# Up layer of a routed feed-forward: second product of one group of eight tokens and first product of the next in one step of four 64x64 tiles

**Trace summary.** One profiled execution on the slowest core, in us unless ns is written; L12 is line 12 of the kernel. 1 busy time (PEld: TensorE's weight loads), 2 busy tenths in 40 slices (PEclk: granted clock), 3 DMA queues, 4 the chain that ended last, 5 costly groups with the idle time before them and its releaser, 6 DMA issues.

```text
span 1463.4 us, 48695 instructions
## 1 busy us (share of the span) xinstructions
PE 1343.1 (92%) x15442; PEld 1068.7 (73%) x15442; DVE 1092.0 (75%) x4099; ACT 1089.5 (74%) x3126; POOL 757.2 (52%) x2380
## 2 busy tenths in 40 slices
PE   6899999999999999999999999999999999998554
PEld 5677777777777777777777777777777777776454
DVE  1357878687878878787887878788786878878543
ACT  2457887887888687787869778787877878786732
POOL 3114556464645546464655646465564647455443
PEclk9899999999999999999999999999999999999756
DMA  9100000000000000000000000000000000000000
GB/s 284 22 15 1 17 2 17 9 17 9 10 16 2 17 9 17 9 10 16 2 19 7 17 9 16 11 2 24 2 17 9 17 10 2 17 2 10 2 9 9
DMA packets 18576, 26.04 MB, mean 18 GB/s; under 512 B 2193, under 2 KB 17170, under 8 KB 18066
## 3 DMA queue, kind: packets, MB, share of 16 engines
q1 hardware_dynamic: 18322, 22.93, 5.3%
HBM read 18.73 MB, written 4.19 MB: 16 GB/s over the span
## 4 chain that ended last, share of the span: by engine, by line
PE 74%; ACT 12%; DVE 7%; issue 4%; POOL 0%; DVEq 0%; POOLq 0%; ACTq 0%
ACT hT L609 9%; PE P L710 8%; PE P L678 8%; PE PT L730 6%; PE P L689 6%; PE P L667 5%; PE G L877 5%; PE F L864 4%; PE F L835 4%; PE X L752 4%; PE G L846 4%; PE S L724 4%; PE S L722 3%; PE G L804 3%; PE P L699 2%
## 5 line engine op out<-in xcount | busy, mean ns | idle before, releaser
L336 POOL COPY chosen_up<-experts 32x128 f32 x1024 | 340.0, 332 | 168.5 <-issue 91.2
L350 POOL COPY chosen_dn<-experts 64x64 f32 x1024 | 225.4, 274 | 238.4 <-issue 179.6
L570 ACT ACTIVATE probs<-probs,neg_max 128x128 f32<-128x128 f32 (+1 forms) x512 | 225.9, 445 | 2.4 <-DVE neg_max L983 0.5
L336 ACT COPY chosen_up<-experts 32x128 f32 x512 | 151.3, 295 | 24.6 <-PE G L846 16.6
L983 DVE CUSTOM_DVE_ANT_0 probs<-S,distance 128x128 f32<-128x128 f32 (+1 forms) x512 | 152.0, 352 | 23.4 <-PE S L724 21.5
L730 PE MATMUL PT<-ident,probs 128*128 128x128 f32 x768 | 136.8, 287 | 2.4 <-ACT probsT L577 1.1
L336 DVE COPY chosen_up<-experts 32x128 f32 x512 | 127.7, 249 | 11.3 <-issue 0.5
L609 ACT ACTIVATE hT<-h 64x1024 f32<-64x1024 f32 x64 | 126.6, 1979 | 7.6 <-DVE h L1111 6.2
L1001 DVE TENSOR_TENSOR probs<-probs,rinv 128x768 f32<-128x768 f32 x128 | 126.7, 990 | 4.4
L710 PE MATMUL P<-xnT,wq 128*128 128x256 f32 x512 | 126.2, 396 | 1.5 <-ACT xnT L523 1.5
L678 PE MATMUL P<-ctxT,wk 128*128 128x256 f32 x512 | 124.9, 387 | 1.6 <-ACT fourier L530 1.6
(11 more groups left out here) (130 smaller groups left out, 3006.0 us busy)
## 6 DMA issues: line engine op xcount, KB each, us to landing
x<-in_x SPq DMA_DIRECT2D x16, 256.0 KB, 2.7
ctxT<-in_ctxT SPq DMA_DIRECT2D x16, 256.0 KB, 2.7
out<-x2b SPq DMA_DIRECT2D x16, 256.0 KB, 2.3
experts<-in_experts_up SPq DMA_DIRECT2D x2, 1024.0 KB, 19.2
wk<-in_xWk SPq DMA_DIRECT2D x1, 1024.0 KB
wo<-in_xWo SPq DMA_DIRECT2D x1, 1024.0 KB
wv<-in_xWv SPq DMA_DIRECT2D x1, 1024.0 KB, 7.9
wq<-in_xWq SPq DMA_DIRECT2D x1, 1024.0 KB, 9.5
```

What stands on the lines that cost most here:

```text
L336: last = copy(to[row:row + D1, n * 2 * F1:(n + 1) * 2 * F1], experts_up[k][:, bass.ds(held[g % LOADED, unit], 2 * F1)])
L350: last = copy(dst, src.rearrange("p (m c) -> p m c", m=2))
L570: act.activation(probs[:, e % 4, lo:hi], probs[:, e % 4, lo:hi], ACT.Exp, bias=neg_max[:, e % 4, rt:rt + 1], scale=-1.0, accum_out=rsum[:, ...
```

**Timings so far.**

- time, median of 3 runs: 1468.99 us (1466.58 to 1470.39)
- time of the profiled execution: 1465.3 us
- span in its profile: 1463.4 us
- mean granted TensorE clock: 0.958 of full speed
- TensorE busy: 1343.1 us, 92%
- VectorE busy: 1092.0 us, 75%
- ScalarE busy: 1089.5 us, 74%
- GpSimd busy: 757.2 us, 52%
- `first` (L835), 2048 records: 87.3 us busy
- `second` (L846), 2048 records: 88.4 us busy

**Task.**

```python
def kmoe(x_flat, W_router, A, B, scale, bias, d_in1, d_in2, d_out1, d_out2, top_k):
    logits = x_flat @ W_router.T
    vals, idx = jax.lax.top_k(logits, top_k)
    probs = jax.nn.softmax(vals, axis=-1)
    xs = x_flat.reshape(-1, d_in1, d_in2)
    Ag = A[idx]
    Bg = B[idx]
    Y = jnp.einsum('nkoi,nij,nkpj->nkop', Ag, xs, Bg)
    out = jnp.einsum('nkop,nk->nop', Y, probs).reshape(-1, d_out1 * d_out2)
    return out * scale + bias
...
h = kmoe(x_flat, W_up, A_up, B_up, scale_up, bias_up, D1, D2, F1, F2, TOP_K)   # D1=D2=32, F1=F2=64
h = jax.nn.gelu(h, approximate=False)
y = kmoe(h, W_down, A_down, B_down, scale_down, bias_down, F1, F2, D1, D2, TOP_K)
```

**Change tried.** The steps `first.v` and `second.v` (eight each per batch) are replaced by nine steps `up.v`. Step `up.v` issues, token pair by token pair, the first product of group v on the two diagonal tiles (bank F) and the second product of group v - 1 on the two tiles beside them (bank G, output on the other half of the partitions). `up.0` holds only first products, `up.8` only second ones. To leave the output where it was, the two halves of the input side are exchanged (`own_parts`, `choose_up`, `keep_up`). The operands of the routing-weight spread move from 64 partitions to 128, with the new half zeroed once at the start. ORDER is a new list; DVE, ACT and GpSimd have the same steps in another order. The waits for the experts' slots still count `second_done`.

```diff
-            def first(c, v):
-
-                take_f("first", v, c)
-                if v == 0:
-                    pe.wait_ge(own_act, at(c, 8, 8))
-                    pe.wait_ge(own_dve, at(c, 8, 8))
-                for name in CHOOSERS:
-                    pe.wait_ge(chosen[name][0], at(c, UP_GROUPS, 2 * v + 2))
+                pe.matmul(G[:, 128:384], route_ones[:, :], route_diag[layer][:, :], start=True, stop=True).then_inc(route_spread[layer], 1)
+
+            def up(c, v):
+
+                if v < UP_PAIRS:
+                    take_f("up", v, c)
+                    if v == 0:
+                        pe.wait_ge(own_act, at(c, 8, 8))
+                        pe.wait_ge(own_dve, at(c, 8, 8))
+                    for name in CHOOSERS:
+                        pe.wait_ge(chosen[name][0], at(c, UP_GROUPS, 2 * v + 2))
+                w = v - 1
+                if w >= 0:
+                    take_g("up", v, c)
+                    wait_f(pe, "up", w, c)
                 for p in range(UP_TOK):
-                    m, b = v * UP_TOK + p, (2 * p + 1) * F1
-                    for half in range(2):
-                        rows = slice(half * F1, (half + 1) * F1)
-                        mm = pe.matmul(F[rows, p * F1:(p + 1) * F1], own[rows, m * F1:(m + 1) * F1],
-                                       chosen_up[v % UP_SLOTS][rows, b:b + F1], start=True, stop=True)
-                mm.then_inc(first_done[0], 1)
-
-            def second(c, v):
-                take_g("second", v, c)
-                wait_f(pe, "first", v, c)
-                for p in range(UP_TOK):
-                    a = 2 * p * F1
-                    for half in range(2):
-                        rows = slice(half * F1, (half + 1) * F1)
-                        mm = pe.matmul(G[rows, p * F1:(p + 1) * F1], W_up[v % 2][rows, p * F1:(p + 1) * F1],
-                                       chosen_up[v % UP_SLOTS][rows, a:a + F1], start=True, stop=True)
-                mm.then_inc(second_done[0], 1)
+                    m, a, b, one = v * UP_TOK + p, 2 * p * F1, (2 * p + 1) * F1, slice(p * F1, (p + 1) * F1)
+                    halves = [slice(half * F1, (half + 1) * F1) for half in range(2)]
+                    if v < UP_PAIRS:
+                        for rows in halves:
+                            mm = pe.matmul(F[rows, one], own[rows, m * F1:(m + 1) * F1],
+                                           chosen_up[v % UP_SLOTS][rows, b:b + F1], start=True, stop=True)
+                        if p == UP_TOK - 1:
+                            mm.then_inc(first_done[0], 1)
+                    if w >= 0:
+                        for rows, other in zip(halves, halves[::-1]):
+                            mm = pe.matmul(G[other, one], W_up[w % 2][rows, one],
+                                           chosen_up[w % UP_SLOTS][rows, a:a + F1], start=True, stop=True)
+                        if p == UP_TOK - 1:
+                            mm.then_inc(second_done[0], 1)
...
-            return dst[:, k, il], src[:, half]
+            return dst[:, k, il], src[:, 1 - half]
...
-                row = half * F1 + k * D1
+                row = (1 - half) * F1 + k * D1
...
-route_diag, route_ones = [spare[:, i * SPREAD:(i + 1) * SPREAD] for i in (0, 1)], spare[:, 2 * SPREAD:2 * SPREAD + P]
+route_diag, route_ones = [sb(f"route_diag{i}", [P, SPREAD]) for i in (0, 1)], sb("route_ones", [P, P])
...
-wait_g(act, "second", UP_PAIRS - 1, c)
+wait_g(act, "up", UP_PAIRS, c)
```

The end of the up layer in the list of steps, before and after (@3 is the lag):

```diff
-... second.5@3 keep_out.6@2 choose_act.15@3 root@1 choose_dve.14@3 pre.5@3 first.6@3
-weigh.6@3 turn_b.7@2 second.6@3 choose_dve.15@3 catch_b.7@2 pre.6@3 first.7@3 weigh.7@3 pv.7@2 keep_out.7@2 second.7@3
-pre.7@3 x1.0@1 x1.1@1 ln2_stats.0@1 ...
+... k_keep.1@1 choose_dve.12@3 choose_dve.13@3 up.6@3 choose_dve.14@3 choose_dve.15@3 weigh.6@3 pre.5@3 catch_a.7@2
+keep_out.6@2 turn_b.7@2 catch_b.7@2 choose_act.14@3 choose_act.15@3 up.7@3 weigh.7@3 pre.6@3 pv.7@2 power@1 up.8@3
+x1_bias@2 keep_out.7@2 root@1 x1.0@1 x1.1@1 pre.7@3 gelu@3 ...
```

More of the change, by code:

```diff
@@ L64 @@
 ORDER = """
[L65 to L69, removed]
@@ L70 @@
-weigh.6@3 turn_b.7@2 second.6@3 choose_dve.15@3 catch_b.7@2 pre.6@3 first.7@3 weigh.7@3 pv.7@2 keep_out.7@2 second.7@3
[L71 to L94, removed]
+pv.4@2 mask.6@2 turn_a.5@2 weigh.2@3 pre.1@3 cross.1@1 choose_pool.10@3 product_q@1 load_ctx@1 keep_out.4@2
@@ new lines @@
+choose_dve.8@3 choose_dve.9@3 catch_a.5@2 score.7@2 choose_act.8@3 lane.1@1 up.3@3 exp.6@2 turn_b.5@2 v.0@1
+choose_act.9@3 choose_act.10@3 pre.2@3 choose_act.11@3 catch_b.5@2 weigh.3@3 pv.5@2 keep_out.5@2 up.4@3 scale.6@2
+choose_pool.11@3 mask.7@2 Q@1 turn_a.6@2 weigh.4@3 choose_act.12@3 catch_a.6@2 k.0@1 v_keep.0@1 exp.7@2 turn_b.6@2
+k.1@1 choose_dve.10@3 pre.3@3 choose_act.13@3 k_keep.0@1 choose_dve.11@3 catch_b.6@2 up.5@3 scale.7@2 pre.4@3 pv.6@2
+choose_pool.12@3 choose_pool.13@3 choose_pool.14@3 choose_pool.15@3 turn_a.7@2 inverse@1 weigh.5@3 x2_bias@3
@@ new lines @@
+k_keep.1@1 choose_dve.12@3 choose_dve.13@3 up.6@3 choose_dve.14@3 choose_dve.15@3 weigh.6@3 pre.5@3 catch_a.7@2
+keep_out.6@2 turn_b.7@2 catch_b.7@2 choose_act.14@3 choose_act.15@3 up.7@3 weigh.7@3 pre.6@3 pv.7@2 power@1 up.8@3
+x1_bias@2 keep_out.7@2 root@1 x1.0@1 x1.1@1 pre.7@3 gelu@3 load_x ln2_stats.0@1 ln2_stats.1@1 ln2_root@1 ln2.0@1
+ln2.1@1 wo.0@2 wo.1@2 ln1_stats x2.0@2 x2.1@2 ln1_root ln3_stats@2 ln3_root@2 ln3@2 turn2@1 ln1 k.2@1 xnT2@1
+router_dn@3 logits_dn.0@3 logits_dn.1@3 logits_dn.2@3 logits_dn.3@3 part@3 fold@3 top_dn@3 gap_dn@3 weights_dn@3 q.0@1
@@ new lines @@
+ln3_turn@2 spread_dn@3 keep_dn@3 q_keep.0@1 score.0@1 mask.0@1 choose_pool.16@3 ln3_keep@2 choose_dve.16@3 k_keep.2@1
+exp.0@1 logits_up@2 top_up@2 choose_dve.17@3 scale.0@1 q.1@1 q.2@1 score.1@1 choose_act.16@3 choose_act.17@3 gap_up@2
+weights_up@2 choose_act.18@3 q_keep.1@1 q_keep.2@1 choose_dve.18@3 mask.1@1 turn_a.0@1 spread_up@2 q.3@1
+choose_dve.19@3 catch_a.0@1 turn_b.0@1 keep_up@2 catch_b.0@1 choose_pool.17@3 choose_pool.18@3 choose_pool.19@3
+exp.1@1 dn_first.0@3 score.2@1 choose_act.0@2 turn1 dn_weigh.0@3 choose_act.19@3 dn_second.0@3 scale.1@1
@@ new lines @@
+choose_act.20@3 choose_pool.20@3 q_keep.3@1 xnT1 pv.0@1 keep_out.0@1 turn_a.1@1 catch_a.1@1 dn_first.1@3 f.0 f.1
+turn_b.1@1 mask.2@1 y_keep.0@3 choose_dve.20@3 choose_act.21@3 choose_pool.21@3 exp.2@1 f_keep.0 dn_weigh.1@3
+choose_dve.21@3 f_keep.1 dn_second.1@3 score.3@1 own_act@2 choose_pool.0@2 own_dve@2 dn_first.2@3 choose_dve.22@3
+catch_b.1@1 scale.2@1 product_kv choose_dve.0@2 mask.3@1 choose_pool.1@2 choose_act.22@3 choose_pool.22@3
+choose_pool.23@3 pv.1@1 y_keep.1@3 v.1@1 turn_a.2@1 k.3@1 catch_a.2@1 dn_weigh.2@3 choose_dve.23@3 keep_out.1@1
@@ new lines @@
+turn_b.2@1 choose_dve.1@2 choose_pool.2@2 score.4@1 choose_act.23@3 catch_b.2@1 exp.3@1 dn_second.2@3 mask.4@1
+v_keep.1@1 y_keep.2@3 dn_first.3@3 scale.3@1 pv.2@1 score.5@1 dn_weigh.3@3 turn_a.3@1 exp.4@1 choose_act.1@2
+dn_second.3@3 choose_act.2@2 scale.4@1 catch_a.3@1 choose_act.3@2 up.0@2 choose_dve.2@2 k_keep.3@1 keep_out.2@1
+choose_act.4@2 turn_b.3@1 cross.0 y_keep.3@3 catch_b.3@1 choose_dve.3@2 v.2@1 weigh.0@2 y_turn@3 mask.5@1 turn_a.4@1
+final@3 lane.0 v_keep.2@1 exp.5@1 store@3 choose_act.5@2 choose_dve.4@2 choose_dve.5@2 choose_pool.3@2 choose_pool.4@2
@@ L95 @@
+choose_pool.5@2 pv.3@1 up.1@2 choose_dve.6@2 weigh.1@2 pre.0@2 choose_act.6@2 f.2 choose_act.7@2 catch_a.4@1 cumulate
+scale.5@1 keep_out.3@1 v.3@1 turn_b.4@1 f_keep.2 score.6@1 choose_pool.6@2 choose_pool.7@2 up.2@2 choose_dve.7@2
+catch_b.4@1 v_keep.3@1 choose_pool.8@2 choose_pool.9@2
 """
 P_USERS = ("turn1", "f", "inverse", "turn2", "k", "v", "q")
-F_USERS = ("ln3_turn", "first", "dn_first", "y_turn")
-G_USERS = ("logits_up", "spread_up", "second", "router_dn", "spread_dn", "dn_second", "y_turn")
+F_USERS = ("ln3_turn", "up", "dn_first", "y_turn")
@@ L101, in steps_in_order @@
+G_USERS = ("logits_up", "spread_up", "up", "router_dn", "spread_dn", "dn_second", "y_turn")
 def steps_in_order():
@@ L122, in run, with turns_of @@
                 steps[name](b, n)
-def turns_of(users):
+def turns_of(users, none):
     turns = {}
     for name, n, b in steps_in_order():
-        if name in users:
+        if name in users and (name, n) != none:
             turns[name, n, b] = len(turns)
@@ L241, in decoder_layer @@
         S = [S0, S1]
-        p_turns, f_turns, g_turns = turns_of(P_USERS), turns_of(F_USERS), turns_of(G_USERS)
+        p_turns, f_turns, g_turns = turns_of(P_USERS, None), turns_of(F_USERS, ("up", UP_PAIRS)), turns_of(G_USERS, ("up", 0))
         fourier_tables, key_tables, attn_tables, ffn_tables = (
@@ L421, in _ @@
         def _(pool):
-            pool.memset(route_ones, 1.0).then_inc(vals_ones, 1)
+            pool.memset(route_ones[:, :], 1.0).then_inc(vals_ones, 1)
             pool.wait_ge(vals_ones, 1)
+            for diag in route_diag:
+                pool.memset(diag[F1:P, :], 0.0).then_inc(vals_ones, 1)
```

(26 more changed lines are left out.)

**Predicted.** The prediction took TensorE, busy 92% of the span, to bound the kernel. Dropping 112 up steps saves 45 to 56 us of TensorE; 80% of 50 us, about 40 us, comes through: 1429 us, range 1408 to 1458.

**Outcome.** The kernel now needs 2.7% less time.

The changed kernel took 1428.34 us (1426.19 to 1430.46) against 1469.07 us (1466.58 to 1470.39) for the kernel before: ratio 0.9725, 95% interval 0.9705 to 0.9744. The profiled span fell from 1463.4 to 1428.6 us.

The account below looks back on a forecast made before the run.

Parts of the forecast that it names:

- four tiles run side by side: Up steps: if the limit is per tile, a merged step of 32 records takes 0.6 to 0.7 us instead of 1.08 us.
- The row for a single tile: Profile row at L792: sixteen records on one tile take 1.15 us, given as about 67 ns each.
- the size of TensorE's saving: 112 of 256 up steps disappear, at 0.4 to 0.5 us each: 45 to 56 us of TensorE.
- 80% of the saving comes through: Of 50 us saved on TensorE, 80%, about 40 us, was taken to shorten the kernel.
- a nearer limit: DVE and ACT, each busy about 75% of the span, become nearer limits once TensorE's up steps shrink.
- the gelu stretch: The wait at the gelu (hT), 9% of the chain, was expected to stay.
- a risk of some 8 us: In the slower case, merged steps' extra waits and the new order cost some 8 us, giving 1477 us.
- The rival: Up steps: 32 ns per record is already TensorE's issue rate, four tiles give nothing; 1477 us, chance of slower 0.09.

**Why the time came out as predicted, though two of its steps were wrong.**

The prediction was 1429 us and the changed kernel took 1428.34 us. Four tiles do run side by side and save TensorE the time that was foreseen. But much less of that saving reached the end than was foreseen, and the new order of steps, counted as no gain, made up for it. That these two errors cancelled to within 1 us is luck.

**The main cause.** The 41 us have two parts. With the new order alone, all products left on the two diagonal tiles, the kernel took 1444.1 us, 25 us less than before (1469.1 us). Four tiles take it on to 1428.3 us, another 16 us. Taken the other way round, four tiles in the old order gave 1444.7 us, 24 us, and the new order a further 16 us. So order and tiles each are worth 16 to 25 us, where the prediction gave all of it to the tiles.

**Right: four tiles run side by side.** The prediction read from two tiles a new record every 64 ns per tile, and took the limit to be the tile's and not the issue's. A merged step of 32 records took 0.62 us, against 1.08 us with the same records on two tiles. The Trainium skill, in "TensorEngine Tiling (Array Packing)", Key Properties, states that tiles operate independently and can load weights and multiply in parallel; by these steps the trace agrees. (The row for a single tile, 16 records in 1.15 us, is 72 ns each and not the 67 ns given with it; 67 ns comes out up to the next step's start. The argument does not hang on it.)

**Right: the size of TensorE's saving.** 112 merged steps at 0.46 us are 51 us, inside the predicted 45 to 56. (TensorE's whole busy time fell by 41.5 us from two tiles to four in the new order, from 1320.9 to 1279.4 us.) With GpSimd's two bias additions cut to 4 of 256 columns, the tiles were worth 46 us at the end (1441.1 us on two tiles, 1395.1 us on four).

**Wrong: that 80% of the saving comes through.** Only 16 us came through in the new order, a third. The prediction named DVE as a nearer limit, but not what made it one. In each batch GpSimd adds two biases (1.27 us each), and beside them DVE's copies of experts, 0.22 us by their median, last until the addition ends, up to 1.33 us. In the batch looked at, both additions of the changed kernel fall on the first four of eight copies, those that the next up step waits for: 4.01 us for the eight, 1.89 us with the additions cut to 4 of 256 columns. Cutting them so took the changed kernel from 1428.3 to 1395.1 us, but the kernel before only from 1469.1 to 1464.4 us and the new order on two tiles from 1444.1 to 1441.1 us. So 30 of the tiles' 46 us were lost to these additions. With two tiles they held DVE's copies as well, for 20.5 us over the run, and it cost 3 us: there TensorE's own work covered it. Plain copies in the place of the additions took 0.61 us each on GpSimd and gave 1401.1 us; as this shortens GpSimd's own work together with the hold, no run parts the two. For the hold speaks that GpSimd's copies for the up step were done before its additions began, and that 30% of the changed kernel's chain of waits is DVE and 2% GpSimd. The Trainium skill, in "GPSIMD Engine Reference", Key points, says that GpSimd shares its SBUF interfaces with VectorE and contends with it when DVE runs in a 2-port mode or reads two SBUF inputs. The trace agrees in that SBUF-to-SBUF copies were held, while a weighing and a bias step that read PSUM ran wholly beside an addition in their usual 0.41 and 0.48 us; in which mode the copies ran is not in the rows.

**Wrong: that the gelu stretch stays and the new order only costs.** The prediction kept the gelu stretch (9% of the chain) and counted the order only as a risk of some 8 us. The order was a gain of 16 to 25 us. Before, TensorE waited 41.6 us in all for the gelu ahead of the down router, about 2.2 us per batch and 8.5 us in the last. In 10 of the other 15 batches the 64 matmuls behind that wait took 2.6 to 3.6 us instead of 2.08; in one of them the granted clock was 0.56 there. With the new order on two tiles the wait is 10.5 us in all, and this group of matmuls is busy 34.8 us instead of 45.8. A key projection (1.9 us) now stands between the output projection and the router, where the wait had been. Wait and matmuls together are 42 us less, and TensorE's idle time ahead of the up steps is 15 us more (11.9 to 26.7 us), which leaves about the 25 us gained. That these make up the order's gain is read from the traces; no run changed them alone, and the order moved much else.

**Tiles and order are not two separate gains.** Four tiles in the old order still waited 36.5 us for the gelu, but the matmuls behind it were busy 34.7 us instead of 45.8. So of the 24 us there up to 11 come from these matmuls, which took 2.08 us again in each of the first 15 batches, and not from tiles side by side; the new order brings the same 11 us. This is one reason why 25 and 24 us apart make only 41 us together.

**The rival.** That the issue of instructions limits two tiles already, so that four give nothing, is refuted: 32 records in 0.62 us are 19 ns each, against 32 ns on two tiles.

**What to carry to other kernels.**

Products that fit a quarter of the array are worth pairing so that all four tiles work at once, with the products for different tiles interleaved in the order of instructions (0.62 us per step here, 0.91 us with one group behind the other, though the kernel's time was the same with both). But the gain of a faster engine must be followed to the next wait: here two small additions on a third engine, which cost 3 to 5 us before, fell on the copies that the faster steps waited for and took 30 of 46 us. And when a change comes with a new order of steps, run each of the two alone before crediting either.

**What the runs showed of the hardware that was not expected.**

- A DVE copy from SBUF to SBUF of 32x128 (0.22 us) that meets a GpSimd addition of 128x512 (1.27 us) lasts until just after that addition ends, up to 1.33 us. Beside a GpSimd copy of the same size (0.61 us) it is held as well, but for the shorter time (up to 0.66 us).
- DVE steps that read PSUM were not held: with all products on two tiles, bias steps and weighings that ran wholly beside an addition took 0.48 and 0.41 us, as elsewhere.
- With the second products issued behind all first ones, the other two tiles began their work 0.29 us into the step: 32 records took 0.91 us, between 0.62 us (interleaved) and 1.08 us (two tiles).
- In the kernel before, 64 matmuls behind an idle stretch of TensorE of 2.2 us took 2.6 to 3.6 us in 10 of 15 batches; in the one at 520 us the granted clock was 0.56 over the window, close to the 1.2 GHz level. In the other five, as the one at 775 us, the same wait left it at 1.00 and they took 2.08 us. With four tiles in the old order the idle stretch was 1.9 us, and they took 2.08 us in all 15.
